# A 32-batch blur, attention and expert pipeline on one core: routing first, weights spread by pair, centred weights, and the blur's middle tap of later groups on VectorE

### Which function is being tuned?

```python
h = max_pool_same(x, 2, 1); h = conv3(h, taps); h = max_pool(h, 2, 2)
# attention, one head of 64, on xn = layernorm(h)
Q, K, V = xn @ Wq + bq, xn @ Wk + bk, xn @ Wv + bv
h = h + softmax(causal(Q @ K.T / 8)) @ V
# experts, E = 8, H = 128
xn = layernorm(h) * gamma + beta
logits = xn @ Wr + br
w = softmax(top_2(logits)), zero elsewhere
for e in range(8):
    y += (gelu(xn @ W1[e] + b1[e]) @ W2[e] + b2[e]) * w[e]
h = h + y
```

### What does the change do?

The order of the calls is rewritten on every engine. Within a step the logits come ahead of the first expert products, the routing weights are formed and transposed before the attention, the second normalisation's transposes (`turn_x2`) stand at the end of the step in place of the start of the next, and the closing transpose of a tile (`close`) stands in the middle of the following step in place of the end of its own. The first three steps are written out by hand. The routing weights are read back with one transfer for each pair of experts, and each `combine` waits for its own.

The projection, router and first expert weights are multiplied once by a centring matrix (identity minus 1/64), so the subtraction of the mean leaves both normalisations: each is one multiplication over the tile instead of four operations with two scalars. For the blur groups 2 to 4 the product with the middle tap leaves TensorE and the copy leaves ScalarE; VectorE multiplies and adds the middle tap while it reads the PSUM bank. In the diff, the parts with the step orders and the first tiles show the new order only, with the old calls left out.

```diff
+        BLUR_BANKS = (hidden, expert, expert, expert, expert)
...
+            def spread(r):
+                i = r % 2
+                sp.wait_ge(w_t_ready, r + 1)
+                sp.dma_start(w_dram[i].rearrange("(a t) -> a t", t=T), w_t[:]).then_inc(w_spilled[i], 16)
+                sp.wait_ge(w_spilled[i], 16 * (r // 2 + 1))
+                for q in range(PAIRS):
+                    sp.dma_start(
+                        w_bc[i][:, q],
+                        w_dram[i].rearrange("(p h t) -> p h t", h=2, t=N)[q].unsqueeze(1).to_broadcast([2, C, N]),
+                    ).then_inc(w_spread[i][q], 16)
...
+            for i, w in enumerate((wq, wk, wv)):
+                act.dma_start(attn_w[:, i], w).then_inc(attn_in, 16)
+            act.dma_start(w1_sb[:], w1.rearrange("e c h -> c e h")).then_inc(w1_in, 16)
+            act.wait_ge(zeroed, 7)
+            nc.scalar.activation(exp_warm[:], minus_half[:, 0:1], ACT.Exp)
...
             def step(k):
                 p, t, r = k, k - 1, k - 2
+                if live(r):
+                    take_x2(r)
                 if live(t):
+                    exps(t)
                 if live(p):
+                    take_x1(p)
+                if live(r):
+                    share_gap(r)
                 if live(t):
+                    take_probs(t)
                 if live(r):
                     gelu(r, 0)
                     gelu(r, 1)
+                if live(p):
+                    take_qk(p)
+                if live(r):
                     for e in range(2, E):
                         gelu(r, e)
+
+            act.wait_ge(ffn_in, 16 * FFN_LOADS)
+            nc.scalar.activation(beta_row[:], beta_sb[:].to_broadcast([C, P]), ACT.Copy).then_inc(row_ready, 1)
             copy_even(0)
+            copy_even(1)
+            take_x1(0)
+            take_qk(0)
+            exps(0)
+            take_w1(0)
+            take_x1(1)
+            take_probs(0)
+            take_w1(1)
+            take_qk(1)
+            exps(1)
+            take_x2(0)
+            share_gap(0)
+            take_probs(1)
+            gelu(0, 0)
+            gelu(0, 1)
+            take_x1(2)
+            gelu(0, 2)
+            gelu(0, 3)
+            take_qk(2)
+            gelu(0, 4)
+            gelu(0, 5)
+            gelu(0, 6)
+            gelu(0, 7)
+            for k in range(3, STEPS):
...
-                odd = (hidden, expert, hidden, expert, expert)[g][1]
                 dve.wait_ge(z_done, 2 * g + 2)
+                if g >= 2:
+
+                    for side in range(2):
+                        last = V.scalar_tensor_tensor(out=z_even[side][:], in0=y_all[:, side, lo:hi].rearrange("p b c -> p (b c)"),
+                                                      scalar=taps_sb[:, 1:2], in1=BLUR_BANKS[g][side][:],
+                                                      op0=ALU.mult, op1=ALU.add)
+                    last.then_inc(z_sides_ready, 1)
+                    dve.wait_ge(z_sides_ready, g - 1)
+                    V.tensor_tensor(h_all[:, lo:hi].rearrange("p b c -> p (b c)"), z_even[0][:], z_even[1][:],
+                                    ALU.max).then_inc(h_ready, 1)
+                    return
...
-            def normalise_1(n):
+            def scale_1(n):
                 dve.wait_ge(rstd1_ready, n + 1)
                 if n >= 1:
                     dve.wait_ge(x1_turned, n)
-                for j in range(J):
-                    last = V.tensor_scalar(xh1[:, j % 2, j // 2], h_all[:, J * n + j], mom1[:, j, 0:1], rstd1[:, j:j + 1],
-                                           ALU.subtract, ALU.mult)
-                last.then_inc(xh1_ready, 1)
+                V.tensor_tensor(xh1[:], batches(h_all, n).rearrange("p (s i) c -> p i s c", s=2),
+                                rstd1[:].rearrange("p (s i) -> p i s", s=2).unsqueeze(3).to_broadcast([P, 2, 2, C]),
+                                ALU.mult).then_inc(xh1_ready, 1)
...
+            def scale_2(t):
+                dve.wait_ge(rstd2_ready, t + 1)
+                V.tensor_tensor(xh2[:], batches(h2_all, t), rstd2[:].unsqueeze(2).to_broadcast([P, J, C]),
+                                ALU.mult).then_inc(xh2_ready, 1)
...
             def combine(d, q):
                 dve.wait_ge(expert_done, PAIRS * d + q + 1)
-                if q == 0:
-                    dve.wait_ge(w_spread[d % 2], 32 * (d // 2 + 1))
+                dve.wait_ge(w_spread[d % 2][q], 16 * (d // 2 + 1))
+                if d >= 1:
+                    dve.wait_ge(sum_step, 3 * (d - 1) + (1, 1, 2, 3)[q])
+                if d == 0 and q == 0:
+                    dve.wait_ge(ffn_main_in, 16 * FFN_MAIN_LOADS)
...
             def step(k):
                 p, t, r, d, o = k, k - 1, k - 2, k - 3, k - 4
+                if live(p + 1):
                     moments_1(p + 1)
                 if live(d):
                     combine(d, 0)
                 if live(r):
+                    rank(r)
+                if live(p + 1):
+                    scale_1(p + 1)
+                if live(r):
+                    choose(r)
                 if live(d):
                     combine(d, 1)
+                if live(o):
+                    finish(o)
+                if live(r):
+                    weigh(r)
+                if live(p):
+                    take_v(p)
+                if live(r):
+                    take_w(r)
                 if live(t):
+                    residual(t)
+                    moments_2(t)
                 if live(d):
                     combine(d, 2)
+                if live(p):
+                    greatest(p)
                 if live(t):
+                    scale_2(t)
                 if live(d):
                     combine(d, 3)
+
...
+            dve.wait_ge(zeroed, 7)
+            dve.wait_ge(consts, 4)
+            V.tensor_tensor(centre[:].rearrange("p (s c) -> p s c", s=2), centre[:].rearrange("p (s c) -> p s c", s=2),
+                            ident[0:C, 0:C].unsqueeze(1).to_broadcast([C, 2, C]), ALU.add).then_inc(centre_ready, 1)
             dve.wait_ge(taps_in, 16)
             V.tensor_scalar(blur_part[:, 0], ident[:], taps_sb[:, 2:3], None, ALU.mult)
             V.tensor_scalar(blur_part[:, 1], ident[:], taps_sb[:, 0:1], None, ALU.mult).then_inc(blur_part_ready, 1)
             V.tensor_scalar(blur[:, 1], ident[:], taps_sb[:, 1:2], None, ALU.mult)
@@ -582,11 +667,64 @@
             V.scalar_tensor_tensor(out=blur[:, 2], in0=below[:], scalar=taps_sb[:, 2:3], in1=blur_part[:, 1],
                                    op0=ALU.mult, op1=ALU.add).then_inc(blur_ready, 1)
             pool_pairs(0)
+            dve.wait_ge(attn_w_centred, 1)
+            for half in (slice(0, C), slice(C, P)):
+                last = V.tensor_copy(wqkv[half, :, half], mixed[half, 0:3 * C].rearrange("p (w c) -> p w c", w=3))
+            last.then_inc(attn_w_ready, 1)
             pool_z(0)
             moments_1(0)
+            pool_pairs(1)
+            dve.wait_ge(ffn_in, 16 * FFN_LOADS)
+            V.tensor_scalar(centre_g[:], centre[:], gamma_sb[:], None, ALU.mult).then_inc(centre_ready, 1)
+            dve.wait_ge(attn_bias_in, 16 * ATTN_BIAS_LOADS)
+            V.tensor_scalar(bq_sb[:], bq_sb[:], SCALE, None, ALU.mult).then_inc(bq_scaled, 1)
+            scale_1(0)
+            pool_z(1)
+            moments_1(1)
+            take_v(0)
+            scale_1(1)
+            greatest(0)
+
+            def take_w1_rest(half):
+                dve.wait_ge(w1_hi_ready, half + 1)
+                V.tensor_tensor(w1_lo[:, 4 * half:4 * half + 4].rearrange("p e h -> p (e h)"), hidden[half][:],
+                                w1_hi[:, 4 * half:4 * half + 4].rearrange("p e h -> p (e h)").bitcast(F32),
+                                ALU.subtract).then_inc(ffn_w_ready, 1)
+
+            pool_pairs(2)
+            take_w1_rest(0)
+            residual(0)
+            moments_2(0)
+            take_v(1)
+            take_w1_rest(1)
+            scale_2(0)
+            greatest(1)
+            dve.wait_ge(folds_done, 1)
+            dve.wait_ge(ffn_main_in, 16 * FFN_MAIN_LOADS)
+            V.tensor_copy(wr_hl[:, 0], mixed[:, 2 * E:3 * E]).then_inc(wr_hi_ready, 1)
+            V.tensor_tensor(b1_f[:], mixed[:, 0:E], b1_sb[:], ALU.add)
+            V.tensor_tensor(br_f[:], mixed[:, E:2 * E], br_sb[:], ALU.add).then_inc(bias_ready, 1)
+            dve.wait_ge(wr_hi_ready, 1)
+            V.tensor_tensor(wr_hl[:, 1], mixed[:, 2 * E:3 * E], wr_hl[:, 0].bitcast(F32), ALU.subtract).then_inc(wr_ready, 1)
+            pool_pairs(3)
+            rank(0)
+            choose(0)
+            pool_z(2)
+            moments_1(2)
+            weigh(0)
+            scale_1(2)
+            residual(1)
+            moments_2(1)
+            take_w(0)
+            pool_pairs(4)
+            scale_2(1)
+            take_v(2)
+            moments_1(3)
+            pool_z(3)
+            greatest(2)
+            scale_1(3)
+            pool_z(4)
```

(233 more changed lines are left out.)

420 lines of the change are left out of this document (153 added, 267 removed).

### What did one profiled run look like?

The page is one execution under the profiler, slowest core; times in us unless marked ns, Lnnn a source line. Parts: engine busy times, 40 slices in busy tenths (PEclk is TensorE's granted clock), DMA queues, the critical chain, the costliest instruction groups (busy, mean ns, idle before and its releaser), DMA issues. The chain is left out here.

```text
span 203.6 us, 2544 instructions
## 1 busy us (share of the span) xinstructions
PE 155.3 (76%) x692; PEld 88.5 (43%) x692; DVE 119.7 (59%) x521; ACT 90.7 (45%) x166; POOL 57.0 (28%) x67
## 2 busy tenths in 40 slices
PE   3929895987949895986989198959939964996162
PEld 1508574464527543643744155437415523432011
DVE  3352576779342995597569559933981794291231
ACT  0121261158193848376584527485583740261000
POOL 8544210110110242144207212420440152043061
PEclk9995899797896998899999669999996995896855
DMA  3799600000027004500820190046009203704601
GB/s 95 194 210 213 90 2 3 0 0 0 2 68 144 2 0 126 109 0 6 189 45 0 53 187 0 0 120 118 0 6 194 38 0 89 146 3 96 139 2 26
DMA packets 14905, 13.82 MB, mean 68 GB/s; under 512 B 6251, under 2 KB 10603, under 8 KB 14891
## 3 DMA queue, kind: packets, MB, share of 16 engines
q1 hardware_dynamic: 13275, 12.72, 28.6%
q0 software_dynamic: 528, 0.80, 2.5%
q10 hardware_dynamic: 1088, 0.13, 0.5%
HBM read 12.47 MB, written 1.18 MB: 67 GB/s over the span
## 5 line engine op out<-in xcount | busy, mean ns | idle before, releaser
L334 ACT ACTIVATE g_sb<-hidden,b_f 128x512 f32<-128x512 f32 x64 | 40.6, 684 | 23.6 <-PE hidden L625 23.5
L634 PE MATMUL expert<-g_sb,w_sb 128*64 128x512 f32 x128 | 40.5, 722 | 4.1 <-DVE yw L445 4.1
L624 PE MATMUL hidden<-x2t,w_hi 128*128 128x512 f32 x64 | 30.5, 476 | 3.9 <-ACT g_sb L334 3.9
L445 DVE SCALAR_TENSOR_TENSOR yw<-expert,b_sb,w_bc 128x512 f32<-128x512 f32 x32 | 23.7, 743 | 12.6 <-DMA w_bc<-w_dram 7.4
L290 POOL TENSOR_TENSOR y<-yw 128x512 f32<-128x512 f32 x8 | 10.2, 1279 | 64.0 <-DVE yw L445 64.0
L625 PE MATMUL hidden<-x2t,w_lo 128*128 128x512 f32 x64 | 26.4, 412 | 0.0
L743 PE MATMUL mixed<-ident,y_sum 128*128 128x128 f32 x32 | 6.9, 352 | 22.9 <-POOL y_sum L302 22.9
L276 POOL TENSOR_TENSOR rstd<-ve,minus_half 128x4 f32<-128x4 f32 x8 | 8.1, 1017 | 39.4 <-DVE ve L430 39.4
L624 PEld LDWEIGHTS hidden<-x2t,w_hi 128*128 128x128 f32 x64 | 12.9, 201 | 13.3 <-issue 11.5
L743 PEld LDWEIGHTS mixed<-ident,y_sum 128*128 128x128 f32 x32 | 4.3, 172 | 27.6 <-POOL y_sum L302 27.6
L541 DVE TENSOR_SCALAR xh<-h_all,mom,rstd 128x64 f32<-128x64 f32 x32 | 13.9, 494 | 2.2 <-POOL rstd L293 1.9
(11 more groups left out here) (118 smaller groups left out, 266.5 us busy)
## 6 DMA issues: line engine op xcount, KB each, us to landing
w_bc<-w_dram SPq DMA_DIRECT2D x16, 512.0 KB, 5.9
x_sb<-in_x SPq DMA_DIRECT2D x3, 672.0 KB, 9.7
out<-h_all SPq DMA_DIRECT2D x8, 128.0 KB, 4.7
w_sb<-in_L_ffn_W POOLq DMA_DIRECT2D x3, 256.0 KB, 8.0
x_sb<-in_x SPq DMA_DIRECT2D x2, 336.0 KB, 3.9
x_sb<-in_x SPq DMA_DIRECT2D x3, 90.0 KB, 11.3
w_dram<-w_t SPq DMA_DIRECT2D x8, 16.0 KB, 1.4
x_sb<-in_x SPq DMA_DIRECT2D x2, 45.0 KB, 4.4
```

The source lines that it names most:

```text
L334: nc.scalar.activation(g_sb[r % 2][e][:], hidden[e % 2][:], ACT.Gelu, bias=b1_f[:, e:e + 1]).then_inc(g_ready, 1)
L445: V.scalar_tensor_tensor(out=yw[q][:], in0=expert[q % 2][:], scalar=b2_sb[:, q:q + 1], in1=w_bc[d % 2][:, q], op0=ALU.add, op1=ALU.mult).t ...
L624: MM(hidden[e % 2][:], w1_hi[:, e], x2t[r % 2][:], start=True, stop=False)
L634: last = MM(expert[q % 2][half * C:(half + 1) * C], w2_sb[:, 2 * q + half], g_sb[d % 2][2 * q + half][:], start=True, stop=True)
```

### What were the times without the change?

| | |
|---|---|
| median of 3 runs | 205.56 us (204.84 to 205.67) |
| the profiled execution | 205.44 us, span 203.6 us |
| granted TensorE clock, mean | 0.871 |
| TensorE busy (matmul) | 155.3 us, 76% |
| VectorE busy | 119.7 us, 59% |
| ScalarE busy | 90.7 us, 45% |
| GpSimd busy | 57.0 us, 28% |

### Did it help?

The edit cost 18.9% of the run time.

The kernel became slower: 246.55 us (244.78 to 249.32) against 205.62 us, a ratio of 1.189 with a 95% interval of 1.181 to 1.198. The ratio compares the fast runs (244.8 us after); the profiled execution, 248.24 us with a span of 246.0 us, is 1.4% above them, and what follows rests on differences far above that.

The account below looks back on a forecast made before the run. From the third step on, the prediction took TensorE's in-order queue and its waits to bound the kernel. Its sum was 205.5 - 14 (pipeline) - 5.5 (drain) - 6 (start-up) = 180 us, range 171 to 191.

Parts of the forecast that it names:

- Moving the closing transpose off the end of the step, and the shorter normalisations, save 2.3 us a step.: Pipeline: closing transpose no longer waits behind GpSimd's last addition; six steps at 2.3 us less give 14 us.
- The normalisations: Both normalisations on VectorE, 0.49 and 0.31 us a piece before: one operation in place of four, 1.5 us less a step.
- VectorE's chain from the logits to the next transposes binds at 16 to 16.5 us.: Pipeline: VectorE's loop logits, closing, residual, moments, scaling, transposes becomes the binding one, at 16 to 16.5 us.
- One transfer for each pair makes the wait for the last weights (5.57 us) go.: Drain: with routing first and one transfer for each pair, VectorE's 5.57 us wait goes, a gain of 5.5 us.
- The start-up gives 6 us, the blur among it.: Start-up: fewer blur products and copies, hand-laid first tiles and less work queued ahead of the first experts take off 6 us.
- The strongest way to the other side: Step stays 18.7 us or more through one shared PSUM bank, prologue eats drain's gain: 207 us; chance of slower 0.04.

### Why was the prediction wrong?

The prediction was 180 us (171 to 191), clearly faster; measured were 246.55 us against 205.62 us before, a ratio of 1.19.

**The main cause.** The broadcast of the routing weights was cut into four transfers a tile, one for each pair of experts, and each was written with the two experts as the outermost dimension (`[2, 64, 512]`) where the old two transfers had 64 partitions outermost. Such transfers kept the DMA engines busy to a mean share of 0.13, as two of sixteen would (0.125), and moved 50 GB/s, against 1.02 and 219 GB/s before. 256 KB took 5.2 us, 1 MB a tile 21 us, and the spill, the 16 KB write of the next tile's weights to DRAM that its read-backs must wait for, took 7.7 us behind them on the queue in place of 1.4. A step of the pipeline grew from 18.7 to 23.75 us. With each transfer instead one row broadcast to 128 partitions, the number and size unchanged (the weights of the second expert of a pair left out), the kernel took 183.7 us. With eight half-size transfers that had 64 partitions outermost, and the full computation, it took 176.7 us. The slow form put alone into the kernel of before took that from 205.8 to 260.2 us.

The Trainium skill, page "DMA: Bandwidth & Descriptors", section "Why a DMA increments its semaphore by 16 and not by 1", says that a transfer is divided over the largest number of engines, at most 16, which divides the slowest dimension of both sides that is not of size one; its section "Rules for kernel authors" warns of a small outermost dimension. By that rule a transfer with 2 outermost gets two engines, and ones with 64 or 128 get sixteen; the shares of 0.13 (2 outermost), 1.02 (64) and 0.83 (128) of these traces agree.

**Step by step.** The span divides at the first product of the second expert layer and at the end of the last GELU. All numbers are us of the traces; "read-back mended" is the change with the old two transfers of the weights put back:

| | before | changed kernel | read-back mended | mended, against before | the prediction |
|---|---|---|---|---|---|
| start-up, to the first second-layer product | 61.3 | 59.4 | 57.8 | -3.5 | -6 |
| pipeline, from there to the last GELU's end | 122.5 | 157.8 | 107.8 | -14.7 | -14 |
| drain | 19.8 | 28.9 | 11.8 | -8.0 | -5.5 |
| span | 203.6 | 246.0 | 177.4 | -26.2 | -25.5 |

That the mended change saves nearly the forecast sum is partly chance: the start-up gave 2.5 us less than forecast and the drain 2.5 us more.

- *Moving the closing transpose off the end of the step, and the shorter normalisations, save 2.3 us a step.* Right in mechanism: with the read-back mended TensorE's wait for GpSimd's sum went from 22.9 us to 2.8, the last tile's alone, and over four steps a step went from 18.6 us to 15.7. Of these 2.9 us, 2.25 us are idle time of TensorE, and 0.6 us its busy time at a granted clock of 1.00 in place of 0.93, which was not forecast. The normalisations were estimated at 1.5 us less of VectorE a tile; they gave 1.6 us in the changed kernel (21.8 to 8.9 us over eight tiles) and 1.1 us with the read-back mended (13.0 us).
- *VectorE's chain from the logits to the next transposes binds at 16 to 16.5 us.* With the slow transfer gone a step took 15.7 us, somewhat shorter. What binds it was not tested. Over those four steps TensorE was busy 92% of the time and VectorE 78%, which does not bear out VectorE; nor is it ruled out, as TensorE still waited for the routing weights that VectorE forms (seven waits, 6.9 us in all).
- *One transfer for each pair makes the wait for the last weights (5.57 us) go.* This is the step that failed. It asked only when a transfer starts and put the cost of its new shape at nothing. In the changed kernel VectorE waited 80.0 us for these transfers instead of 7.4, and the drain alone grew by 9.1 us. With a shape that is fast the step holds: with the eight half-size transfers VectorE waited for none of them. With the old two transfers and the rest of the change a wait of 4.30 us was left, but the weights are formed earlier, and VectorE could start on them 2.1 us after the last GELU in place of 8.5. That is 6.4 of the 8.0 us by which this drain is shorter; the last eight products took 1.94 us in place of 3.68, at a granted clock of 0.89 in place of 0.62 over the drain, which was not forecast.
- *The start-up gives 6 us, the blur among it.* 3.5 us came with the read-back mended, and not even that is certain. Up to 45 us the program is the same in the changed kernel, in the one with each transfer one row to 128 partitions and in the one with the read-back mended, yet the first second-layer product came at 59.4, 61.7 and 57.8 us, with a granted clock from 30 to 45 us of 0.73, 0.61 and 0.77; before it was 61.3 us, at 0.89. What the middle tap on VectorE gives or costs by itself was not run. VectorE does pay for it: six operations of 0.74 us that were not there.
- *The strongest way to the other side was named as the logits, closing and attention sharing one PSUM bank (207 us).* That was not what happened; the shape of the transfers was not among the ways considered.

### What carries over to other kernels?

When a broadcast or a load is cut up so that the consumer can start sooner, write down the outermost dimension of both sides of each new transfer, and price it at the rate that goes with it before anything is gained from the earlier start. Here it was 50 GB/s with 2 outermost and 219 GB/s with 64. A DMA share that stays flat at 0.13, two sixteenths, while an engine waits for data can mean two full DMA engines and not idle bandwidth; here the wait went when the shape was changed. And a slow transfer delays also the small one behind it on the queue: here a 16 KB write of weights went from 1.4 to 7.7 us, and the next tile's read-backs could not be issued before it had landed.

### What did the runs show beside that?

The single multiplication that replaces the four of the second normalisation has two durations. The first two tiles' take 0.42 to 0.43 us. In the kernel that has the whole change but the old two transfers of the weights, the other six took 1.45 to 1.50 us, each started about 0.1 us after an addition on GpSimd (start us, duration us):

```profile
84.35 1.28 POOL L327 TENSOR_TENSOR y<-y,yw 128x512 f32<-128x512 f32 x1
84.46 1.46 DVE L553 TENSOR_TENSOR xh<-h_all,rstd 128x256 f32<-128x256 f32 x1
```

In the changed kernel the same operation started about as that addition ended for four of these six tiles and took 0.41 us; the other two started beside it and took 1.45 and 1.50 us. One of each kind:

```profile
141.69 1.28 POOL L327 TENSOR_TENSOR y<-y,yw 128x512 f32<-128x512 f32 x1
142.92 0.41 DVE L553 TENSOR_TENSOR xh<-h_all,rstd 128x256 f32<-128x256 f32 x1
...
189.49 1.28 POOL L327 TENSOR_TENSOR y<-y,yw 128x512 f32<-128x512 f32 x1
189.55 1.50 DVE L553 TENSOR_TENSOR xh<-h_all,rstd 128x256 f32<-128x256 f32 x1 [0.45 <-POOL rstd L305]
```

So in the faster pipeline VectorE gave back 1 us a step here; whether the step grew by it is not shown, and no run took the two apart on purpose. The Trainium skill, page "GPSIMD Engine Reference", says that GpSimd's SBUF interfaces are shared with VectorE and names operations with two SBUF inputs as contending, which is the case of this one; the two durations agree with that.

Instructions that did not change also ran at other clocks in the start-up: from 30 to 45 us the mean granted clock was 0.61 in the kernel with each transfer one row to 128 partitions and 0.77 in the one with eight half-size transfers, though the programs differ only in those transfers, the first of which starts after 45 us, and the first product of the second expert layer came at 61.7 and 58.0 us. At the first closing transpose they stood at 83.7 and 77.5 us, which is 6 of the 7 us between the two kernels; after it both have the same step of about 15.6 us. From 30 to 33 us the first had a granted clock of 0.50 (1.2 GHz) and the second of 1.00 (2.4 GHz), though TensorE had been busy all of the 4 us before that in both (mean granted clock there 0.85 and 1.00). Why the clock was granted differently stays open.
